# Four fused graph layers: stored blocks begin the last layer beside the attention tail, its diagonal moves to VectorE, loops are written out, and the second layer gets two accumulators

## What was changed

Layer 1 writes its sums to two PSUM banks in turn; the projection and the logits of the attention come out of one product with a merged weight (`w2s`); ScalarE writes xT straight from PSUM into `xt`. Layer 0's norm is written straight into `xb`. In layer 3 the diagonal part goes from GpSimd to VectorE, which works on the sum in PSUM (bank 7); chunk 0 begins with three stored blocks and ends with the fourth, beside the tail of the attention; loads run ahead in another order; and most loops over chunks are written out.

```diff
+FRESH = (0, 2, 4, 6)
+STORED = (1, 3, 5, 7)
...
+def block_order(c):
+    return STORED[:3] + FRESH + STORED[3:] if c == 0 else tuple(range(NBLK))
...
+        ws = wp[:, W2N:W2N + 2 * HEADS]
+        w2s = wp[:, W2T:W2T + F + 2 * HEADS]
...
+        def acc(c):
+            return bank[0] if c % 2 else bank[7]
...
 # SyncE
+            sp.wait_ge(l2_mult, NCH * NT - 2)
+            load_s(0, 1)
+            load_s(0, 5)
             sp.wait_ge(l2_mult, NCH * NT)
...
 # GpSimd
-                nc.gpsimd.tensor_copy(xb[:, chunk(c)], stage[:, :]).then_inc(l0_x_kept, 1)
...
-                pool.wait_ge(l1_xt, c + 1)
-                nc.gpsimd.tensor_copy(xt[:, chunk(c)], stageT[:, :]).then_inc(l1_xt_kept, 1)
...
-                nc.gpsimd.tensor_tensor(tiles(t0[:, :]), tiles(xt[:, chunk(c)]), at, ALU.mult).then_inc(l3_diag, 1)
-                pool.wait_ge(l3_diag, c + 1)
-                nc.gpsimd.tensor_tensor(t1[:, :], t0[:, :], xb[:, chunk(c)], ALU.add).then_inc(l3_rest_in, 1)
...
 # TensorE
             def l1_attend(c):
                 pe.wait_ge(l1_xt, c + 1)
+                wide = F + 2 * HEADS
                 for t in range(TPC):
-                    last = mm(bank[2][...], stageT[:, t * P:(t + 1) * P], ws[:, :], start=True, stop=True)
-                for t in range(TPC):
-                    last = mm(bank[1][...], stageT[:, t * P:(t + 1) * P], wp[:, W2T:W2T + F], start=True, stop=True)
+                    last = mm(bank[1 + t // 2][:, t % 2 * wide:(t % 2 + 1) * wide],
+                              xt[:, c * CH + t * P:c * CH + (t + 1) * P], w2s, start=True, stop=True)
...
-                    if tail and b == 0:
-                        pe.wait_ge(l1_acc_taken, c)
-                    products(1, xb, c, b, l1_mult)
+                    products(acc(c), xb, b, l1_mult)
...
+            l2_tail_low(NCH - 1)
+            pe.wait_ge(l2_h, NCH - 1)
+            l3_block(0, 1)
+            l2_tail_numerators(NCH - 1)
+            l3_block(0, 3)
+            l3_block(0, 5)
+            l3_block(0, 0)
+            l2_transpose(NCH - 1)
+            l3_block(0, 2)
+            l2_project(NCH - 1)
+            for b in block_order(0)[5:-1]:
+                l3_block(0, b)
+            pe.wait_ge(l2_h, NCH)
+            l3_block(0, block_order(0)[-1])
+            for c in range(1, NCH):
+                for b in block_order(c):
+                    l3_block(c, b)
...
 # ScalarE, layer 1
-                fn(stageT[:, :], bank[7], ACT.Copy).then_inc(l1_xt, 1)
+                fn(xt[:, chunk(c)], bank[6], ACT.Copy).then_inc(l1_xt, 1)
...
+                l1_take(c - 1)
                 if not first_tail:
                     l1_exp(c - 2)
                 kept_sense(c - 1, 2)
+                l1_relu(c - 1)
                 kept_seed(c, 0)
                 kept_store(c - 1, 2)
-                l1_relu(c - 1)
...
 # ScalarE, start of layer 3
-            seed(0, 0, fresh=True)
-            seed(0, 2, fresh=True)
-            sense(0, 0)
+            seed(0)
+            seed(1)
+            sense(0)
             l2_rstd_seed(NCH - 1)
             l2_normalise(NCH - 1)
+            seed(2)
             l2_keep_x(NCH - 1)
             l2_keep_xt(NCH - 1)
+            sense(1)
...
 # VectorE, layer 3
-                then(v.tensor_tensor(pre[:, :], t1[:, :], bank[0], ALU.add))
-                variance(pre, l3_var)
+                for t in range(TPC):
+                    q = slice(t * P, (t + 1) * P)
+                    step(v.scalar_tensor_tensor(out=bank[7][:, q], in0=xt[:, c * CH + t * P:c * CH + (t + 1) * P],
+                                                scalar=sdg[:, c * TPC + t:c * TPC + t + 1], in1=bank[7][:, q],
+                                                op0=ALU.mult, op1=ALU.add))
+                o.settle()
+                dve.wait_ge(l2_x_kept, NCH)
+                then(v.tensor_tensor(bank[7], bank[7], xb[:, c * CH:(c + 1) * CH], ALU.add))
+                l2_variance(bank[7])
+                o.settle()
+                l2_aggregate(l3_var)
...
-                normalise(pre, l3_norm)
+                normalise(bank[7], l3_norm)
...
+            cut(0)
+            cut(1)
+            cut(2)
             l2_invert(NCH - 1)
+            refine(0)
             l2_combine(NCH - 1)
             o.settle()
             l2_aggregate()
             l2_scale(NCH - 1)
+            refine(1)
+            cut(3)
+            refine(2)
             l2_keep_h(NCH - 1)
+            cut(4)
+            for m in range(3, NM):
...
```

More of the change, by code:

```diff
@@ L41 @@
 ODD = NT // 2
+FRESH = (0, 2, 4, 6)
+STORED = (1, 3, 5, 7)
+NF = len(FRESH)
+NS = len(STORED)
+NM = NCH * NF
 PER_L0, PER_L1, PER_L2, PER_L3 = 23, 21, 15, 18
@@ L47, in half_masked, with multiplied @@
     return nt % 2 == 1
+def block_order(c):
+    return STORED[:3] + FRESH + STORED[3:] if c == 0 else tuple(range(NBLK))
+def multiplied(c, b):
+    return c * NBLK + block_order(c).index(b) + 1
 def masked_squares(nt):
@@ L154, in gnn_layers_kernel @@
         neg_h = attd[:, :, :].rearrange("p h m -> p (h m)")
-        sel_n = wp[:, W2N:W2N + 2 * FO]
-        sel_d = wp[:, W2N + 2 * FO:W2N + 2 * FO + 2 * HEADS]
+        sel_n = wp[:, W2N + 2 * HEADS:W2N + 2 * HEADS + 2 * FO]
+        sel_d = wp[:, W2N + 2 * HEADS + 2 * FO:W2N + 4 * HEADS + 2 * FO]
         wd_h = sb("wd_h", [P, NT, 2])
@@ L175, in chunk, with with_logits, fresh, sensed @@
             return bass.ds(c * CH, CH)
+        def acc(c):
+            return bank[0] if c % 2 else bank[7]
+        def with_logits(t0, t1):
+            return ps[:, 1:3, 0:2 * (F + 2 * HEADS)].rearrange("p b (t k) -> p b t k", t=2)[:, :, :, t0:t1]
         def sum_bank(c):
-            return ps[:, bass.ds(c, 1), :].rearrange("p a q -> p (a q)")
+            return bank[4 + c % 2]
+        def fresh(m):
+            return ring[:, m % RING, :, :].rearrange("p t q -> p (t q)")
+        def sensed(m):
+            return inv[:, FRESH[m % NF], :]
         s_wp, s_cp, s_rp, s_xt, s_xt_rest = (sem("in_" + n) for n in ("weights", "columns", "rows", "xT", "xT_rest"))
@@ L290, in _, with load_r @@
                     layer2(c, b)
-            def load_r(c, j):
-                sp.dma_start(ring[:, j, :, :].rearrange("p t q -> p (t q)"),
-                             adjT[bass.ds(c * NBLK + 2 * j, 1)].rearrange("a p w -> (a p) w")).then_inc(blk_in[j], 16)
+            def load_r(m):
+                sp.dma_start(fresh(m), adjT[m // NF * NBLK + FRESH[m % NF]]).then_inc(blk_in[m % RING], 16)
             def load_s(c, b):
-                sp.dma_start(inv[:, b, :], s_dram[bass.ds(c * KEPT + b // 2, 1)].rearrange("a p w -> (a p) w"))\
-                    .then_inc(kp_in[b // 2], 16)
@@ L301, in _ @@
-            for j in range(RING):
-                sp.wait_ge(l2_mult, NCH * NT - (RING - 1 - j) * TPB)
-                load_r(0, j)
+                sp.dma_start(inv[:, b, :], s_dram[c * NS + STORED.index(b)]).then_inc(kp_in[STORED.index(b)], 16)
+            for m in range(RING - 1):
+                sp.wait_ge(l2_mult, NCH * NT - (RING - 1 - m) * TPB)
+                load_r(m)
             for j in range(KEPT):
                 sp.wait_ge(kp_out[j], 16 * NCH)
+            sp.wait_ge(l2_mult, NCH * NT - 2)
@@ L306, in _ @@
+            load_s(0, 1)
+            load_s(0, 5)
             sp.wait_ge(l2_mult, NCH * NT)
[L307 to L318, removed]
+            for b in STORED:
+                if b not in (1, 5):
+                    load_s(0, b)
+                if b == 3:
+                    load_r(RING - 1)
@@ L320, in store @@
             def store(c):
                 sp.wait_ge(l3_norm, c + 1)
[L322 to L328, removed]
+                sp.dma_start(out[:, c * CH:(c + 1) * CH], stage[:, :]).then_inc(l3_stored, 16)
+            for c in range(NCH):
+                for b in range(NBLK):
+                    if b in FRESH:
+                        m = c * NF + FRESH.index(b)
+                        if m + RING < NM:
+                            sp.wait_ge(l3_inv, m + 1)
+                            load_r(m + RING)
+                    elif c + 1 < NCH:
+                        sp.wait_ge(l3_mult, multiplied(c, b))
+                        load_s(c + 1, b)
+                if c > 0:
+                    store(c - 1)
@@ L404, in setup, with products @@
                 pe.wait_ge(s_ident, 2)
-            def products(layer, x, c, b, done):
+            def products(to, x, b, done):
                 for t in range(TPB):
                     jt = b * TPB + t
-                    last = mm(bank[0], x[:, jt * P:(jt + 1) * P], ring[:, b % RING, t, :],
+                    last = mm(to, x[:, jt * P:(jt + 1) * P], ring[:, b % RING, t, :],
                               start=(jt == 0), stop=(jt == NT - 1))
@@ L442, in l0_chunk @@
                         pe.wait_ge(s_xa[b], 16)
-                    products(0, xa, c, b, l0_mult)
+                    products(bank[0], xa, b, l0_mult)
```

(226 more changed lines are left out.)

31 lines of the change are left out of this document (8 added, 23 removed).

## What the kernel has to compute

```python
x = LN(x + relu(inv_deg * (A' @ x) @ W0.T + b0))      # layer 0, A' = alpha*adj + (1-alpha)*I
x = LN(x + gru(relu(adj @ x @ Wm.T + bm), x))         # layer 1, a GRU cell
h = (x @ W2.T).reshape(n, 4, 32)                      # layer 2, attention with four heads
C = alpha_src[None] + alpha_dst[:, None]
tau = adj.T[..., None] * exp(max(0.2 * C, C))
x = LN(x + einsum('mnh,nhf->mhf', adj.T[..., None] * tau / tau.sum(1), h) + b2)
mask = (adj < 0.5) & ~eye                             # layer 3, a radial function of adj
S = where(mask, exp(-(1/r - 1/mu)**2 / (2*sigma**2)), 0)      # r = adj where mask
x = LN(x + S @ (x @ W3 + b3))
```

## The kernel as it stood

| | before |
|---|---|
| median of the timed runs | 1628.16 us |
| the profiled execution, its own time | 1628.5 us |
| its span | 1626.7 us |
| busy PE, DVE, ACT, POOL | 1521.0, 1486.2, 1011.7, 868.3 us |

### Its profile

One profiled execution on the slowest core, in us unless ns is written; L12 is line 12 of the kernel. 1 busy time (PEld: TensorE's weight loads), 2 busy tenths in 40 slices (PEclk: granted clock), 3 DMA queues, 4 the chain that ended last, 5 costly groups with the idle time before them and its releaser, 6 DMA issues.

```text
span 1626.7 us, 24587 instructions
## 1 busy us (share of the span) xinstructions
PE 1521.0 (94%) x8502; PEld 580.1 (36%) x8502; DVE 1486.2 (91%) x2080; ACT 1011.7 (62%) x1224; POOL 868.3 (53%) x303
## 2 busy tenths in 40 slices
PE   8999999999999969999999999999999996888887
PEld 3444444444444422232323323232322322333333
DVE  5888888899999879899999999999999998999996
ACT  1000005999999855565565565555565559999995
POOL 0010011122111149999999999999999981111211
PEclk9999999999999979999999999999999997999999
DMA  9788788898888703222323222222232235676661
GB/s 391 261 278 283 276 285 292 309 344 331 325 322 334 293 30 105 79 105 78 105 79 104 81 102 84 99 79 104 79 104 79 104 110 221 265 270 264 264 264 45
DMA packets 43850, 310.09 MB, mean 191 GB/s; under 512 B 4993, under 2 KB 4994, under 8 KB 6658
## 3 DMA queue, kind: packets, MB, share of 16 engines
q1 hardware_dynamic: 39026, 273.91, 46.4%
q10 hardware_dynamic: 4752, 35.13, 5.3%
HBM read 273.37 MB, written 35.65 MB: 190 GB/s over the span
## 4 chain that ended last, share of the span: by engine, by line
PE 64%; DVE 17%; ACT 10%; issue 7%; DMA 1%; ACTq 1%; POOL 1%; DVEq 0%; SPq 0%
PE ps L410 15%; PE ps L624 12%; PE ps L581 12%; PE ps L594 11%; PE ps L675 5%; DVE ring L1371 3%; DVE work L1316 2%; ACT work L749 2%; DVE ring L1378 2%; PE ps L459 2%; DVE work L1187 2%; ACT work L743 2%; DVE work L1379 1%; DVE work L1192 1%; ACT work L753 1%
## 5 line engine op out<-in xcount | busy, mean ns | idle before, releaser
L361 POOL TENSOR_TENSOR work<-work,ring 128x1536 f32<-128x1536 f32 (+1 forms) x256 | 741.4, 2936 | 11.0 <-DVE work L1316 11.0
L1316 DVE SCALAR_TENSOR_TENSOR work<-ps,wn,ring 128x512 f32<-128x512 f32 x1024 | 678.4, 742 | 17.5 <-ACT ps L867 14.8
L581 PE MATMUL ps<-work,en 128*1 128x512 f32 x1024 | 265.8, 595 | 7.9 <-DVE work L1316 7.9
L624 PE MATMUL ps<-work,gat 128*32 128x512 f32 x1280 | 265.5, 593 | 4.7 <-POOL work L361 4.6
L594 PE MATMUL ps<-work,gat 128*32 128x512 f32 x512 | 262.5, 594 | 6.3 <-ACT work L914 6.3
L583 PE MATMUL ps<-work,wd_m 128*3 128x512 f32 x512 | 263.0, 595 | 0.0
L582 PE MATMUL ps<-work,wd_h 128*2 128x512 f32 x512 | 263.0, 595 | 0.0
L606 PE MATMUL ps<-ring,wd_a 128*3 128x512 f32 x512 | 262.3, 594 | 0.0
L624 PE MATMUL ps<-work,wp 128*32 128x512 f32 x512 | 261.7, 593 | 0.0
L675 PE MATMUL ps<-work,xt 128*128 128x512 f32 x512 | 228.5, 601 | 27.2 <-ACT work L966 25.4
L410 PE MATMUL ps<-ring,xb 128*128 128x512 f32 x512 | 228.9, 598 | 8.4 <-ACT agg L801 8.4
(11 more groups left out here) (207 smaller groups left out, 2895.9 us busy)
## 6 DMA issues: line engine op xcount, KB each, us to landing
ring<-in_adjT_dram SPq DMA_DIRECT2D x160, 1024.0 KB, 5.1
ring<-in_adj_dram SPq DMA_DIRECT2D x64, 1024.0 KB, 4.9
s_kept<-work ACTq DMA_DIRECT2D x32, 1024.0 KB, 5.7
work<-s_kept SPq DMA_DIRECT2D x32, 1024.0 KB, 4.8
out_dram<-stage SPq DMA_DIRECT2D x8, 256.0 KB, 5.3
xt<-in_x_T_dram ACTq DMA_DIRECT2D x1, 1536.0 KB, 8.0
xa<-in_x_nat_dram SPq DMA_DIRECT2D x1, 1024.0 KB, 12.7
wp<-in_wpack_dram SPq DMA_DIRECT2D x1, 704.0 KB, 15.2
```

The costliest lines, as they stand in the source:

```text
L361: nc.gpsimd.tensor_tensor(tau2[:, nt % NTAU, 0:k, :], tau[:, nt % NTAU, 0:k, :], a.unsqueeze(1).broadcast_to([P, k, CH]), ALU.mult).then_i ...
L581: mm(bank[5][h * FO:h * FO + 1, :], en[:, nt, h:h + 1], tau[:, slot, h, :], **flags)
L624: last = mm(bank[4][h * FO:(h + 1) * FO, :], g, tau2[:, slot, h, :], **flags)
L1316: v.scalar_tensor_tensor(out=tau[:, nt % NTAU, h, :], in0=bank[h], scalar=wn[:, nt, h:h + 1], in1=a, op1=ALU.mult, op0=ALU.is_lt if h == M ...
```

## A guess before measuring

It took ScalarE's chain to bound layer 1, VectorE, almost without pause, layer 3, and the inversions layer 3's start. The gains 5 + 1.5 + 4 - 0.8 + 2, about 12 us, gave 1616 us, range 1608 to 1622.

## On the chip

About level: a run takes 0.18% less time than it did.

The kernel took 1625.09 us after the change (median of 20 runs, 1622.58 to 1627.92) against 1628.28 us before (20 runs in the same session, 1625.56 to 1631.1). The ratio is 0.9982, with a 95% interval of 0.9975 to 0.9988: faster by 0.18%, some 3 us, where 12 had been forecast. The profiled execution took 1625.9 us, its span is 1623.9 us.

The account below looks back on a forecast made before the run.

Parts of the forecast that it names:

- Layer 1 gains 5 us as ScalarE's pause of 0.69 us per chunk goes with GpSimd's copy of xT.: Layer 1: without GpSimd's copy beside VectorE's slow refinement (3.25 us against 2.29), ScalarE's wait goes; seven times 0.69 gives 5 us.
- Another 1.5 us from the merged logits and the shorter path at the end of layer 1.: End of layer 1: the merged logits and the shorter path there were to give another 1.5 us.
- The second accumulator brings nothing.: Layer 1: the second accumulator frees TensorE, which is not what ends last there; no gain counted.
- Layer 3 gains 0.6 us per chunk, since VectorE gets back 1.8 us and pays 1 for the diagonal.: Layer 3: VectorE regains 1.8 us, pays about 1 for the diagonal; period of some 33 us falls 0.6, 4 over seven chunks.
- The start of layer 3 gains 2 us.: Start of layer 3: early stored blocks move 2.25 us of waiting off ScalarE's path; VectorE may wait about 5; 2 us counted.
- The last tail grows by 0.8 us.: End of layer 3: the last tail was to grow by 0.8 us, subtracted from the gain.
- On the other side, a stall of VectorE, a dearer diagonal and a new wait in layer 1 give 1633 us.: Layers 1 and 3: projection stalls VectorE, diagonal costs 2.5 us more per chunk, layer 1 waits anew: 1633 us; slower 0.04.

## Looking back

### Why the prediction promised four times what came

The forecast was 1616 us (1608 to 1622); the kernel took 1625.09, faster by 0.18%, an outcome within 0.2%, which had been given a chance of 0.06. The main cause of the measured outcome: GpSimd's two operations no longer stand in VectorE's way in layer 3, which gave 4.2 us over six chunks (32.89 us a chunk before, 32.19 after), and the rest of what was expected did not come or was given back, because one GpSimd addition stayed in layer 1 and because the projection was put behind a block that had to wait.

- *Layer 1 gains 5 us as ScalarE's pause of 0.69 us per chunk goes with GpSimd's copy of xT.* This step failed, and it was the largest. The pause had been put down to the operation that overlapped the slow pass longest. Its ending tells better: the slow pass ended 2.15 us after the end of the addition that the change left in place, and the pause after the change is 0.71 us. With this addition cut down to 8 columns, the pass took 2.29 us instead of 3.27, the pause was gone, the time per chunk was 37.82 us instead of 38.78, and the kernel took 1620.62 us, 4.5 less. So some 5 us were there to be had, but only with this addition out of the way as well: the copy's removal alone left the pause as it was. What the copy had cost was 0.4 us in the next cut, which nothing waited for.
- *Another 1.5 us from the merged logits and the shorter path at the end of layer 1.* About right: the stretch fell from 30.53 to 28.21 us in the two profiles, by less against those of the experiments (29.74 with the same layer of the kernel before, 28.94 and 28.95 with that of the kernel after). No run takes the two parts of the term from each other. From the last sum of layer 0 to the start of layer 2 the whole layer gained about 1 us, where 6.5 had been forecast.
- *The second accumulator brings nothing.* Right: the copy of the sum no longer holds up TensorE's products with `adj` (8.4 us of waits before, none after), but before a later product TensorE now waits 12.1 us for the instruction with which VectorE takes the projection out of PSUM (`gat`), where it had waited 3.8, and the seven chunks took 270.27 us before and 271.05 after.
- *Layer 3 gains 0.6 us per chunk, since VectorE gets back 1.8 us and pays 1 for the diagonal.* The size held: 0.7 us per chunk over six chunks. The account behind it held in part. The two slow passes did give back 0.72 and 1.08 us, and ScalarE's waits for VectorE over the six chunks fell from 5.1 us to 0.3. In the kernel before with GpSimd's two operations cut down to 8 columns, the loops in place, a chunk took 31.93 us, so these two operations were what had cost the time. But what stops the gain is ScalarE, which is busy for 190.7 of the 193.1 us; it is not the difference between 1.8 and 1. With the diagonal and the residual left out of VectorE, a chunk still took 32.11 us, so VectorE had room for them, and that the difference came near the 0.7 is partly luck.
- *The start of layer 3 gains 2 us.* The early stored blocks were to move 2.25 us of ScalarE's waiting out of the way. This step failed: the start lost 1.0. The wait of VectorE for the projection had been seen and put at 5 us; it was 6.61, and it was passed on to ScalarE as 2.57 + 0.58 us, which the estimate had not followed. Of the 6.61, some 2.7 us are by estimate the clock, as the block ahead of the projection took 6.43 us and the next one 3.70. With the projection put ahead of that block, the stretch fell from 54.20 to 50.60 us and the kernel took 1621.98 us. No run shows what the early stored blocks bring by themselves.
- *The last tail grows by 0.8 us.* Mis-sized: it grew by 1.3 us, from 8.6 to 9.9. The diagonal and the residual take 1.83 us there where one addition of 0.69 stood; with them left out the tail took 7.9 us.
- *On the other side, a stall of VectorE, a dearer diagonal and a new wait in layer 1 give 1633 us.* The terms of this sum were not given; 2.5 us more in each of seven chunks would alone be 17.5. The stall came, the dearer diagonal did not.

The sum as measured in the profiles, for layer 1 and for the start, the periods and the tail of layer 3: about -1 + 1.0 - 4.2 + 1.3, or -2.9 us, against a difference of the medians of 3.2.

The slow passes follow one pattern, by the spans of this case. VectorE's passes with two SBUF inputs and GpSimd's operations do not run side by side: an addition of GpSimd that takes 1.30 us after the last chunk of layer 1, where VectorE is idle, has a span of 5.31 us beside two passes of VectorE. By this reading it works only after the second of them, from 440.14 to 441.29 us, and it holds up the third pass by about that much (3.27 us instead of 2.29). The Trainium skill has a rule for this in "SBUF — State Buffer", section "Who interferes with whom": a VectorE instruction with two SBUF inputs contends with a GpSimd instruction that reads SBUF, and the pair of ports that they share is an exclusive lock. The trace agrees, as the two operations of GpSimd in layer 3 held up VectorE's passes by 0.72 and 1.08 us, and an addition of only 8 columns ended just behind a pass, at 434.24 against 434.19 us.

### What to carry to other kernels

Where an operation has grown longer, look at which other engine's operation ended a fixed time before it, not at which one lay beside it longest: a span of GpSimd may be mostly waiting. Where several GpSimd operations lie beside slow passes, find the one that holds up the pass on which another engine waits, before a gain is counted on the removal of another: here the one that went had cost 0.4 us that nothing waited for. When work is moved ahead into another engine's wait, follow the queue behind it: here a projection of 1 us, one place too late in TensorE's order, cost 3 us.

### What had not been expected

Executions of one kernel differ by more than some of these terms: 1625.56 to 1631.1 us before. One place of it is in layer 0. From 40 to 50 us the granted clock of TensorE was 0.83 of full speed in the profile before and in that after, so that a part of the stretch ran at the lower level of 1.2 GHz; a wait of 2.37 us came ahead of it, and the next block of eight matmuls took 5.38 us. In the profile with the addition cut down, the same wait of 2.37 us was followed by a clock of 1.00 and a block of 3.68 us. The timeline of TensorE, before and with the addition cut down:

```profile
42.08 1.02 PE L418 MATMUL ps<-ones,rows 128*128 128x1 f32 x8 [2.37 <-DVE rows L1135]
42.96 5.38 PE L410 MATMUL ps<-ring,xa 128*128 128x512 f32 x8
```

```profile
42.11 1.02 PE L428 MATMUL ps<-ones,rows 128*128 128x1 f32 x8 [2.37 <-DVE rows L1147]
43.00 3.68 PE L420 MATMUL ps<-ring,xa 128*128 128x512 f32 x8
```

So the block differs by 1.7 us with the clock. This is a part of the reason why the profiled execution with the addition cut down took 1615.51 us, while the median was 1620.62, and it is why the terms above are taken from stretches between marks. The other executions of that kernel fit: the mean granted clock was 0.986 and 0.985 in those of 1615.51 and 1616.45 us, and 0.982 or 0.983 in the four from 1620.56 to 1622.82 us. Where else these four lost time is not shown, as no trace of them is kept.
